# Scatters to spare rows behind the table in place of skipped indices, in a graph kernel with sorted edges

**Profiler page.** How to read it: one execution, slowest core, us unless ns; L and a number is a source line. 1 busy time by engine, 2 the same in 40 slices (tenths; PEclk the granted TensorE clock), 3 DMA queues, 4 the chain that set the end, 5 groups by cost and what they waited for, 6 DMA issues and landing times.

```text
span 4053.7 us, 54925 instructions
## 1 busy us (share of the span) xinstructions
PE 2035.2 (50%) x12363; PEld 1700.7 (42%) x12363; DVE 1888.2 (47%) x8740; ACT 1251.3 (31%) x2912; POOL 2722.4 (67%) x2779
## 2 busy tenths in 40 slices
PE   3444444489955444444899991000000000699995
PEld 2333333378843333333788880000000000688885
DVE  3333333355534333333688883111111111599999
ACT  0110111068840101110677771111111111355554
POOL 4677777767646777777675006777767777577776
PEclk8665666689976666665899995555555555655555
DMA  7443443167731111111666661111111111455554
GB/s 282 156 141 125 140 139 109 42 197 246 247 112 41 47 47 46 46 46 42 188 208 212 207 192 59 46 46 46 46 44 47 46 46 46 155 183 187 183 184 137
DMA packets 288449, 482.71 MB, mean 119 GB/s; under 512 B 65296, under 2 KB 119640, under 8 KB 288392
## 3 DMA queue, kind: packets, MB, share of 16 engines
q1 hardware_dynamic: 212712, 364.18, 27.0%
q0 software_dynamic: 75680, 117.90, 10.7%
HBM read 286.54 MB, written 208.65 MB: 122 GB/s over the span
## 4 chain that ended last, share of the span: by engine, by line
POOL 39%; PE 25%; issue 19%; DVE 11%; DMA 3%; SPq 2%; ACT 0%; DVEq 0%; POOLq 0%; ACTq 0%
POOL got L500 23%; POOL hop L508 9%; POOL msg_sum L508 7%; PE ps L838 6%; PE ps L871 4%; PE ps L873 4%; PE ps L902 3%; DVE res L1055 2%; DVE stats L986 2%; PE ps L876 2%; PE ps L552 1%; DVE yy L1095 1%; SPq L1354 1%; DMA got<-in_x_dram,st_gat 1%; DVE junk L349 1%
## 5 line engine op out<-in xcount | busy, mean ns | idle before, releaser
L576 PE MATMUL ps<-part,src_eq 128*128 128x129 f32 x16 | 4.2, 442 | 1004.0 <-DMA part<-hop 1004.0
L500 POOL DMA_INDIRECT got<-n_table,st_gat x392 | 373.7, 953 | 183.0 <-issue 118.2
L508 POOL DMA_INDIRECT msg_sum<-run,st_sca x392 | 387.3, 988 | 147.9 <-issue 118.3
L500 POOL DMA_INDIRECT got<-in_x_dram,st_gat x392 | 379.1, 967 | 154.5 <-issue 116.1
L508 POOL DMA_INDIRECT hop<-run,st_sca x392 | 383.8, 979 | 119.4 <-issue 119.1
L543 PE MATMUL ps<-ident,got 128*128 128x128 f32 x784 | 176.6, 416 | 557.2 <-DMA got<-n_table,st_gat 283.5
L919 ACT ACTIVATE aT<-ps 128x512 f32<-128x512 f32 x588 | 329.7, 594 | 341.1 <-PE ps L838 333.0
L576 PEld LDWEIGHTS ps<-part,src_eq 128*128 128x128 f32 x16 | 3.6, 329 | 1004.4 <-DMA part<-hop 1004.4
L349 DVE CUSTOM_DVE_ANT_0 junk<-ps,hot 128x256 f32<-128x256 f32 x392 | 166.5, 425 | 531.9 <-PE ps L373 531.9
L543 PEld LDWEIGHTS ps<-ident,got 128*128 128x128 f32 x784 | 155.8, 222 | 567.5 <-issue 297.2
L500 POOL DMA_INDIRECT got<-x_table,st_gat x196 | 189.5, 967 | 298.7 <-SPq L1370 239.3
(11 more groups left out here) (226 smaller groups left out, 5622.4 us busy)
## 6 DMA issues: line engine op xcount, KB each, us to landing
hop<-zeros SPq DMA_DIRECT2D x66, 774.0 KB
rin<-msg_sum SPq DMA_DIRECT2D x196, 258.0 KB
xin<-in_x_dram SPq DMA_DIRECT2D x196, 256.0 KB, 3.8
msg_sum<-zeros SPq DMA_DIRECT2D x33, 774.0 KB
hin<-hop SPq DMA_DIRECT2D x98, 258.0 KB
rin<-hop SPq DMA_DIRECT2D x98, 258.0 KB
n_table<-res SPq DMA_DIRECT2D x98, 256.0 KB
hin<-n_table SPq DMA_DIRECT2D x98, 256.0 KB
```

The costliest lines, as they stand in the source:

```text
L500: pool.indirect_dma_start(got[:, h, g, j, 0:c], None, tab, bass.IndirectOffsetOnAxis(ap=st_gat[:, h, g, j:j + 1], axis=0)).then_inc(ph.gat ...
L508: pool.indirect_dma_start(ph.table, bass.IndirectOffsetOnAxis(ap=st_sca[:, h, j:j + 1], axis=0), run[:, h, j, :], None, bounds_check=bound ...
```

**Timings so far.**

| | before |
|---|---|
| time, median of 3 | 4057.29 us |
| profiled execution | 4055.71 us, span 4053.7 us |
| GpSimd (POOL) busy | 2722.4 us, 67% |
| TensorE (PE) busy | 2035.2 us, 50% |
| VectorE (DVE) busy | 1888.2 us, 47% |
| ScalarE (ACT) busy | 1251.3 us, 31% |
| chain that ended last | POOL 39%, PE 25%, issue 19%, DVE 11%, DMA 3% |
| queue of the indirect DMAs | 75,680 packets, 117.90 MB, 10.7% of 16 engines |

**Computes.**

```python
# layers l = 0, 1                             row = src, col = dst (dst is sorted)
m = jnp.concatenate([h[row], h[col]], axis=-1)
m = jax.nn.relu(m @ Wm1[l].T + bm1[l])
m = m @ Wm2[l].T + bm2[l]
agg = jax.ops.segment_sum(m, col, num_segments=N_NODES)
upd = jnp.concatenate([h, agg], axis=-1) @ Wu[l].T + bu[l]
h = _layer_norm(h + upd, gamma[l], beta[l])
...
# hops, on the result of the layers
agg, deg = (h, ones)
for _ in range(hop + 1):
    agg = _spmm(row, col, edge_attr, agg, n)   # segment_sum(val[:, None] * v[col], row)
    deg = _spmm(row, col, edge_attr, deg, n)
```

**Change tried.** No scatter carries a bounds check any more. Each of the tables msg_sum, hop1 and hop2 grows by P * T = 25,088 rows behind its old end (TRASH). An edge that doesn't end a run gets the row TRASH + p * T + t of its own, worked out as row + same * (trash_row - row), and a merged row that isn't to be written goes to trash_row likewise. VectorE's preparation of the indices gets more operations for this, and GpSimd one more iota. The zeroing and the gather of hop1 keep to the old part of the tables. The scatters of the sort, whose indices are always inside, lose their bounds too.

```diff
@@ -33,7 +33,6 @@
 W = D + 1
 EPS = 1e-5
 BATCH = 7
-SKIP = 1 << 17
 DIGIT = 256
 QUAD = 4
 RING = 4
@@ -50,8 +49,10 @@
     HEAD = N + 1
     TAIL = HEAD + P
     ZROWS = 12
-    TR = -(-(TAIL + P) // (P * ZROWS)) * P * ZROWS
-    ZDMAS = TR // (P * ZROWS)
+
+    TRASH = -(-(TAIL + P) // (P * ZROWS)) * P * ZROWS
+    TR = TRASH + P * T
+    ZDMAS = TRASH // (P * ZROWS)
     ROWS = QUAD * P
     UNITS = -(-N // ROWS)
     LAST = N - ROWS
@@ -92,6 +93,8 @@
         part_i = sb("part_i", [P, 1], I32)
         head_row = sb("head_row", [P, 1])
         tail_row = sb("tail_row", [P, 1])
+        trash_row = sb("trash_row", [P, T])
+        trash_i = sb("trash_i", [P, T], I32)
         eps = sb("eps", [P, 1])
         zeros = sb("zeros", [P, ZROWS * W])
 
...
@@ -393,7 +395,7 @@
                 for j in range(BATCH):
                     pool.indirect_dma_start(
                         target, bass.IndirectOffsetOnAxis(ap=pos[:, h, j:j + 1], axis=0), load4[:, h, j, :],
-                        None, bounds_check=bounds[P * T - 1], oob_is_err=False).then_inc(ph.sent[h], 16)
+                        None).then_inc(ph.sent[h], 16)
 
             batch(0, 0, True)
             batch(0, 1, True)
@@ -418,8 +420,10 @@
             link(dve, dve.tensor_scalar(tmp2[:, :], keyf[:, :], -1.0, head_row[:, 0:1], ALU.mult, ALU.add))
             link(dve, dve.tensor_tensor(tmp1[:, :], tmp1[:, :], tmp2[:, :], ALU.mult))
             link(dve, dve.tensor_tensor(tmp2[:, :], keyf[:, :], tmp1[:, :], ALU.add))
-            link(dve, dve.scalar_tensor_tensor(out=tmp2[:, 0:T - 1], in0=es.same[:, 1:T], scalar=float(SKIP),
-                                               in1=tmp2[:, 0:T - 1], op0=ALU.mult, op1=ALU.add))
+
+            link(dve, dve.tensor_tensor(tmp1[:, :], trash_row[:, :], tmp2[:, :], ALU.subtract))
+            link(dve, dve.tensor_tensor(tmp1[:, 0:T - 1], tmp1[:, 0:T - 1], es.same[:, 1:T], ALU.mult))
+            link(dve, dve.tensor_tensor(tmp2[:, 0:T - 1], tmp2[:, 0:T - 1], tmp1[:, 0:T - 1], ALU.add))
             link(dve, dve.tensor_copy(tmp2[:, T - 1:T], tail_row[:, :]))
             link(dve, dve.tensor_copy(es.sca[:, :], tmp2[:, :]))
 
@@ -437,8 +441,11 @@
                     dve.tensor_tensor(merge_f[:, 2 * a + b, :], es.eq[:, 2 * a + b, :], earlier[:, :],
                                       ALU.mult).then_inc(prep_masked, 1)
             dve.wait_ge(prep_count, turn + 1)
-            link(dve, dve.tensor_scalar(merge_w[:, :], ps[:, 6, 2 * P:2 * P + 2], 0.0, float(SKIP), ALU.is_gt, ALU.mult))
-            link(dve, dve.tensor_tensor(es.widx[:, :], merge_w[:, :], es.hk[:, :], ALU.add))
+            link(dve, dve.tensor_scalar(merge_w[:, :], ps[:, 6, 2 * P:2 * P + 2], 0.0, None, ALU.is_gt))
+            link(dve, dve.tensor_tensor(tmp1[:, 0:2], trash_row[:, 0:2], es.hk[:, :], ALU.subtract))
+            link(dve, dve.tensor_tensor(tmp1[:, 0:2], tmp1[:, 0:2], merge_w[:, :], ALU.mult))
+            link(dve, dve.tensor_tensor(tmp1[:, 0:2], tmp1[:, 0:2], es.hk[:, :], ALU.add))
+            link(dve, dve.tensor_copy(es.widx[:, :], tmp1[:, 0:2]))
 
         def prep_tensor(pe, es, turn):
             pe.wait_ge(prep_diag, turn * 2 + 2)
@@ -507,7 +514,7 @@
                 for j in range(BATCH):
                     pool.indirect_dma_start(
                         ph.table, bass.IndirectOffsetOnAxis(ap=st_sca[:, h, j:j + 1], axis=0), run[:, h, j, :],
-                        None, bounds_check=bounds[TR - 1], oob_is_err=False).then_inc(ph.sent[h], 16)
+                        None).then_inc(ph.sent[h], 16)
 
             gather(0, 0, True)
             gather(0, 1, True)
@@ -529,7 +536,7 @@
             for b in range(2):
                 pool.indirect_dma_start(
                     ph.table, bass.IndirectOffsetOnAxis(ap=es.widx[:, b:b + 1], axis=0), merged[:, b, :],
-                    None, bounds_check=bounds[TR - 1], oob_is_err=False).then_inc(ph.stored, 16)
+                    None).then_inc(ph.stored, 16)
 
         def edge_tensor(pe, ph):
             es = ph.es
...
@@ -1308,7 +1315,7 @@
         e0 = EdgePhase(0, by_dst_set, msg_sum, [(x, 0, D), (x, 1, D)], 0, low_pass)
         e1 = EdgePhase(1, by_dst_set, msg_sum, [(n1_table, 0, D), (n1_table, 1, D)], 1, high_pass)
         e2 = EdgePhase(2, by_src_set, hop1, [(x1_table, 1, D)], None, None)
-        e3 = EdgePhase(3, by_src_set, hop2, [(hop1, 1, W)], None, None, e2)
+        e3 = EdgePhase(3, by_src_set, hop2, [(hop1[0:TRASH, :], 1, W)], None, None, e2)
 
         block = ctx.enter_context(nc.Block())
 
@@ -1351,7 +1358,7 @@
             assert n == LOADS + 1
 
             def zero(tab, a, signal):
-                sp.dma_start(tab.rearrange("(p a j) c -> p a (j c)", p=P, j=ZROWS)[:, a, :], zeros[:, :])\
+                sp.dma_start(tab[0:TRASH, :].rearrange("(p a j) c -> p a (j c)", p=P, j=ZROWS)[:, a, :], zeros[:, :])\
                   .then_inc(signal, 16)
 
             for a in range(ZDMAS):
@@ -1380,6 +1387,7 @@
             pool.wait_ge(s_const, 2)
             pool.iota(digits_i[:, :], pattern=[[1, DIGIT]], base=0, channel_multiplier=0).then_inc(s_const, 1)
             pool.iota(part_i[:, :], pattern=[[1, 1]], base=0, channel_multiplier=1).then_inc(s_const, 1)
+            pool.iota(trash_i[:, :], pattern=[[1, T]], base=TRASH, channel_multiplier=T).then_inc(s_const, 1)
             pool.affine_select(out=ident[:, :], in_=ident[:, :], compare_op=ALU.not_equal, fill=1.0,
                                base=0, pattern=[[-1, P]], channel_multiplier=1).then_inc(s_const, 1)
 
@@ -1387,7 +1395,6 @@
                                base=0, pattern=[[1, P]], channel_multiplier=-1).then_inc(s_const, 1)
             pool.affine_select(out=upto[:, :], in_=ones[:, :], compare_op=ALU.is_ge, fill=0.0,
                                base=0, pattern=[[1, P]], channel_multiplier=-1).then_inc(s_const, 1)
-            bounds.update({n: pool.snap(pool.to_reg(n)) for n in (N - 1, TR - 1, P * T - 1)})
             if_unsorted(pool, resort_pool)
             edge_pool(pool, e0)
             sort_pool(pool, low_pass, by_low)
@@ -1425,7 +1432,7 @@
             pe.wait_ge(s_falls, 1)
             pe.matmul(ps[:, 6, 0:1], ones[:, :], falls[:, :], start=True, stop=True).then_inc(s_fallen, 1)
             pe.wait_ge(s_load, 16 * (LOADS + 1))
-            pe.wait_ge(s_const, 7)
+            pe.wait_ge(s_const, 8)
             for k in range(9):
                 last = pe.transpose(ps[:, k // 4, (k % 4) * P:(k % 4 + 1) * P], nat[:, 1 + k, :], ident[:, :])
             last.then_inc(s_wt, 1)
...
@@ -1498,6 +1505,7 @@
             dve.tensor_copy(digits_b[:, :], digits_i[:, :])
             dve.tensor_scalar(head_row[:, :], part_i[:, :], float(HEAD), None, ALU.add)
             link(dve, dve.tensor_scalar(tail_row[:, :], part_i[:, :], float(TAIL), None, ALU.add))
+            link(dve, dve.tensor_copy(trash_row[:, :], trash_i[:, :]))
 
             dve.wait_ge(s_load, 16 * (LOADS + 1))
             for k, c in enumerate((0, 3, 4, 5, 6)):
```

More of the change, by code:

```diff
@@ L230, in graph_kernel @@
         LOADS = 24
-        bounds = {}
         def flat(v, n):
@@ L1293, in batch @@
                         by_low, bass.IndirectOffsetOnAxis(ap=pos[:, 0, j:j + 1], axis=0), load4[:, 0, j, :],
-                        None, bounds_check=bounds[P * T - 1], oob_is_err=False).then_inc(sort_sent, 16)
+                        None).then_inc(sort_sent, 16)
             batch(0, True)
@@ L1482, in _ @@
             dve.tensor_copy(falls_i[:, :], ps[:, 6, 0:1]).then_inc(s_flag, 1)
-            dve.wait_ge(s_const, 7)
+            dve.wait_ge(s_const, 8)
             if_unsorted(dve, resort_vector)
```

**Forecast.** GpSimd, building indirect DMAs one after another, was taken to bound the four edge stages. 4057.3 minus 23.9 for unchecked edge scatters plus 1.5 for added work gave 4035, rounded up to 4036 us; range 4024 to 4061.

**Outcome.** New time over old: 0.9966, so close to no change.

| | before | after |
|---|---|---|
| time, median of 8 runs each | 4056.93 us (4053.50 to 4060.63) | 4043.21 us (4041.52 to 4045.84) |
| profiled execution | 4055.71 us, span 4053.7 us | 4043.02 us, span 4041.1 us |

The ratio is 0.9966, 95% interval 0.9955 to 0.9977: 13.7 us faster. The forecast of 4036 us was 7 us too low, and the measured time lies in its range of 4024 to 4061 us.

A forecast was written before the change was run, and what follows sets the result against it.

The forecast's parts named there:

- The cause: Edge scatters: building each one gets shorter on GpSimd without its bounds check, 28 to 33 ns each.
- GpSimd sets the pace of the edge stages, and the gaps between its indirect DMAs stay: Four edge stages: GpSimd builds one indirect DMA after another; the 0.30 us gap before each is independent of bounds and stays.
- A check is worth 28 to 33 ns on a scatter: Edge scatters: checked ones take 977 and 972 ns, unchecked gathers 944 ns; the difference was put down to the check.
- The forecast's two rows: Edge stages, median DMA durations: scatters with bounds at 977 and 972 ns, gathers without bounds at 944 ns.
- The forecast's own rival, that it is all direction: Edge scatters: the 28 ns come from indexing the destination, only additions remain, 4059 us; chance of the same time 0.32.
- The sum: Edge scatters of four stages: 392 times 33 ns plus 392 times 28 ns saved, 23.9 us.
- The sort lies behind TensorE: The sort's 392 scatters are issued under dense stages that TensorE bounds, so they are off the path.
- Skipped rows cost GpSimd nothing, nor does writing them: Scatters: skipped rows don't show in GpSimd's time; some 30 more written rows per scatter of 128 should be hidden.
- Added work shows with 1 to 2 us: Index preparations: extra VectorE operations and one iota, estimated 1 us each time, of which about 1 to 2 us shows.
- a wait of 0.3 us before the first hop scatter: First scatter of hop: said to have waited 0.3 us for VectorE, used in estimating how much added work shows.

**Why the forecast had the right cause and too large a gain.**

**The cause: shown.** The gain comes from the bounds check that the edge scatters no longer carry. With the check put back on all scatters and everything else of the change kept, the kernel took 4056.3 us against 4057.2 for the kernel before, and the gain of 13.7 us was gone. With the edge scatters alone unchecked and the sort's checked again, it took 4039.6 us against 4054.8, the same gain as the full change (4043.2 against 4056.9).

**GpSimd sets the pace of the edge stages, and the gaps between its indirect DMAs stay: right.** The 0.30 us before each indirect DMA didn't move. When the gathers were made 53 ns slower by a check of their own, 1176 of them, the kernel lost 66 us, 62 of them being the DMAs' own.

**A check is worth 28 to 33 ns on a scatter: wrong, and the step that missed.** The forecast took the whole difference between a checked scatter (972 to 977 ns) and an unchecked gather (944 ns) for the check. Measured between kernels on the same chip, a scatter into a hop table goes from 974 to 962 ns and from 972 to 959 ns: the check is 12 to 13 ns. A scatter into msg_sum goes from 978 to 971 and from 977 to 968 ns at the median, and over all 784 edge scatters the mean falls by 12 ns. The other 14 to 15 ns of a hop scatter stay when the check is gone (962 beside a gather of 947, 959 beside one of 945), so they belong to scattering in place of gathering. This order holds for unchecked DMAs only: with a check on it a gather took 1000 ns, more than a checked scatter's 974. The forecast's two rows differed in two things, check and direction, and no row of the kernel before held one of them fixed. The forecast's own rival, that it is all direction, held for a little more than half of the 28 ns. The forecast also set 976 ns for the sort's scatters beside these medians; 976 is a mean, and their median is 972 ns, that of a scatter into a hop table, so what it read from them stands.

**The sum: 23.9 us forecast for the edge scatters, 9.6 to 9.7 us found.** The runs were made on two chips. On one of them, between the kernel with checked edge scatters and the one with unchecked ones and the spare rows (972 and 959 ns into hop tables), the 784 edge scatters are 9.7 us shorter (387.1 and 383.8 us against 383.0 and 378.2 us). The four edge stages are 10.3 us shorter, 7.2 of it in the two hop stages, where the scatters account for 5.6 us and the gathers for most of the rest. Between the kernel with every check put back, measured on the other chip, and the changed kernel, whose gathers both read 947 ns, the scatters are 9.6 us shorter and the edge stages 12.8 us; the gathers, with the same median, make up 3.9 us more in sum, and why is open. Between the two profiles of the original and the changed kernel, which by their gathers (944 and 947 ns) seem to come from two chips, the edge stages are 9.9 us shorter.

**How much of the 13.7 us the edge stages hold: 10 to 13 us.** In the profiles of the original and the changed kernel 2.4 us more come from the last dense stage, which has no indirect DMA. In the eight profiles of this study it took between 578.5 and 582.9 us, with 555 us of VectorE and 410 us of GpSimd in every one. It followed no change of mine: 580.4 us with every check put back and 580.5 us in the changed kernel, 582.8 us both with checked edge scatters and with unchecked ones in the pair on one chip. What sets it stays open. With the interval of the ratio the gain is 9 to 18 us, so the edge stages alone can be all of it.

**The sort lies behind TensorE: right for the gain.** Its scatters went from 972 to 962 ns in the changed kernel, and the dense stages they run in, 337 and 521 us, moved by 0.2 us at most. Putting the sort's check back cost nothing.

**Skipped rows cost GpSimd nothing, nor does writing them: right.** 33 more rows are written by each scatter, and the DMA share of an edge stage rose by two points, as from 16% to 18%; with the check put back and these rows still written, a scatter into a hop table took 974 ns on one chip (972 in the kernel before on the other) and the kernel its old time. The Trainium skill, "Perfetto Trace Analysis", section "DMA Instruction — SWDGE (GPSIMD)", says that such an instruction's profiled end is when the last DSP has finished generating descriptors, and not when the DMA engines have moved the data. The trace agrees: the instruction is over in about 1 us, and from a scatter's issue to its landing the median is 2.3 us, before and after.

**Added work shows with 1 to 2 us: wrong, it shows nothing.** The forecast took a wait of 0.3 us before the first hop scatter as a sign that VectorE was just late. The trace of the changed kernel at the start of the first hop stage (start us, duration, engine, line) says otherwise:

```profile
2448.17 1.16 POOL L507 DMA_INDIRECT got<-x_table,st_gat  x1 [242.27 <-SPq L1377]
2448.49 0.36 DVE L424 TENSOR_TENSOR tmp<-trash_row,tmp 128x196 f32<-128x196 f32 x1
2448.89 0.36 DVE L425 TENSOR_TENSOR tmp<-tmp,src_same 128x195 f32<-128x195 f32 x1
2449.29 0.36 DVE L426 TENSOR_TENSOR tmp<-tmp 128x195 f32<-128x195 f32 x1
...
2457.79 0.17 DVE L666 MEMSET run<- 128x129 f32 x1
...
2460.86 0.17 DVE L620 COPY st_gat<-src_gat 128x7 int32<-128x7 int32 x1 [2.91 <-ACT msg L608]
...
2461.01 2.71 DVE L655 SCALAR_TENSOR_TENSOR run<-run,src_same,msg 128x129 f32<-128x129 f32 x7
...
2474.97 0.99 POOL L515 DMA_INDIRECT hop<-run,st_sca  x1 [0.31 <-issue]
```

The preparation with its added operations runs under the first gathers. VectorE is done with it at 2458 us, then waits 2.9 us for the first messages and has their running sums at 2464 us, and GpSimd comes to its first scatter at 2475 us, 0.31 us after its last gather. The 0.3 us was the ordinary gap under another name. In the first message stage the first scatter waits for the zeroing of its table (17.8 us before, 22.1 us after) and starts at 110.9 and 110.8 us, so the preparation is hidden there as well.

**Not settled.** The price of a check on one and the same instruction was not one number. With the sort's check removed and nothing changed at the edge scatters, they took 985 ns in place of 974 and the kernel lost 8 us. From that kernel (985 ns, 4065.4 us) to the changed one (962 ns, 4043.2 us) the edge scatters' check is worth 23 ns each and 22 us in all, near the forecast's sum; from the kernel before it is worth about half of that. So the order in which checks are taken away decides what each seems to be worth. What makes the difference is open: keeping the check on a branch that never runs didn't bring the 972 back (984 ns), and exchanging the two bound registers did nothing (972 ns). It isn't what had run before, since it holds from the first stage on, and it isn't the register; how the program is laid out was not held fixed in any run. The unchecked edge scatters into hop tables were at 962 ns on one chip, with an unchecked sort, and at 959 ns on the other, with a checked one.

**What to carry to other kernels.**

Where an engine builds descriptors one DMA after another and sets the pace, some nanoseconds on each are the whole gain, so take their price from two rows that differ in one thing only: a checked scatter against an unchecked gather gave more than twice the check's price. Rows written to spare places cost nothing that could be measured here, with the DMA engines busy 18 to 20% in three edge stages and 42% in one, so an index that is always valid and needs no check was the better choice, by 0.3%. And a wait as long as the ordinary gap between two instructions can be just that gap, whatever releaser stands beside it; when the engine named had finished tells whether it was late.

**What was not expected of the hardware.**

- A bounds check costs a gather 53 ns (947 to 1000, one kernel) and a scatter into a hop table 12 to 13 ns (974 to 962, 972 to 959), all with 128 rows. Unchecked, the scatter is the longer one; checked, the gather is.
- A checked scatter into a hop table took 972 to 974 ns when the sort's scatters were checked too, and 984 to 985 ns when they were not, with the same instruction; an unchecked one took 959 to 962 ns in all three kernels that have it.
- The same unchecked gather of x_table took 944 to 946 ns in three kernels on one chip and 947 ns in two kernels on the other.
